# Layer-two partial sums of row blocks 0 to 2 kept transposed in SBUF and turned once

### What is the reference?

```python
# x: 8192 x 64, adj: 8192 x 8192, weights 64 x 64, all float32
x = layernorm(x + (adj @ x) @ W0)
a = adj + eye(n)
dinv = a.sum(axis=1) ** -0.5            # 0 where the degree is 0
x = layernorm(x + (dinv[:, None] * a * dinv[None, :] @ x) @ W1)
```

### What was edited?

A non-final part of layer two of row blocks 0, 1 and 2 has no end and no turn. It becomes a step "keep": VectorE adds the PSUM bank to a buffer of that row block in `held`, with the features still on the partitions. The final part of such a block is added to the same buffer on its way to `agg_sb` (VectorE, where ScalarE copied it), and is turned once. `held` grows from 2 to 5 buffers of 2 KB a partition, and a bank emptied by a keep is waited for through a semaphore of its own. By the plan nine parts turn into keeps: four of block 0, three of block 1, two of block 2; eleven of the twenty layer-two turns stay.

```diff
+KEPT_BLOCKS = 3
 
     def end(layer, bank, b, final=False):
+        if layer == 2 and not final and b < KEPT_BLOCKS:
+            steps.append(("keep", bank, b))
+            return
         turn()
...
 def has_batches(end_step):
     _, layer, bank, b, _ = end_step
-    return b > 0 and (layer == 1 or bank == KEPT)
+    return b > 0 and (layer == 1 or bank == KEPT) or layer == 2 and b < KEPT_BLOCKS
...
-        held = sb("held", [P, 2, COLS])
+        held = sb("held", [P, KEPT_BLOCKS + 2, COLS])
...
+        def held_of(b):
+            return held[:, b if b < KEPT_BLOCKS else KEPT_BLOCKS + b % 2]
...
                     if emptied:
-                        pe.wait_ge(agg_copied, emptied)
+                        pe.wait_ge(agg_copied if emptied[0] == "end" else part_kept, emptied[1])
...
                         dve.wait_ge(halves_turned, 2 * n_end)
-                        dve.wait_ge(combined, b)
+                        if layer == 2 and b < KEPT_BLOCKS:
+                            dve.wait_ge(part_kept, latest_keep[b])
+                        else:
+                            dve.wait_ge(combined, b)
                         v.tensor_tensor(agg_sb[:], banks_ps[:, bank, :],
-                                        agg_sb[:] if layer == 1 else held[:, b % 2], ALU.add
+                                        agg_sb[:] if layer == 1 else held_of(b), ALU.add
                                         ).then_inc(agg_copied, 1)
                     n_end += 1
+                elif step[0] == "keep":
+                    _, bank, b = step
+                    n_keep += 1
+                    dve.wait_ge(chunk_used, n_stream)
+                    if b in latest_keep:
+                        dve.wait_ge(part_kept, latest_keep[b])
+                    elif b:
+                        dve.wait_ge(combined, b)
+                    if b or b in latest_keep:
+                        kept = v.tensor_tensor(held_of(b), banks_ps[:, bank, :], held_of(b), ALU.add)
+                    else:
+                        kept = v.tensor_copy(held_of(b), banks_ps[:, bank, :])
+                    kept.then_inc(part_kept, 1)
+                    latest_keep[b] = n_keep
```

More of the change, by code:

```diff
@@ L223, in place_banks @@
 def place_banks(plan):
-    parts, ends, latest, emptied = [], 0, {}, {}
+    parts, ends, keeps, latest, emptied = [], 0, 0, {}, {}
     for step in plan:
@@ L229, in place_banks @@
             bank = step[2]
-            parts.append([bank not in latest, False, emptied.pop(bank, 0)])
+            parts.append([bank not in latest, False, emptied.pop(bank, None)])
             latest[bank] = parts[-1]
@@ L236, in place_banks @@
             latest.pop(step[2])[1] = True
-            emptied[step[2]] = ends
+            emptied[step[2]] = ("end", ends)
+        elif step[0] == "keep":
+            keeps += 1
+            latest.pop(step[1])[1] = True
+            emptied[step[1]] = ("keep", keeps)
     return parts
@@ L341, in two_layers @@
         agg_copied = sem("agg_copied")
+        part_kept = sem("part_kept")
         halves_turned = sem("halves_turned")
@@ L584, in _ @@
                     for q in range(2):
-                        nc.scalar.copy(held[quarter(q), b % 2],
+                        nc.scalar.copy(held_of(b)[quarter(q)],
                                        banks_ps[quarter(P1[1]), D_BANK[1], :]
@@ L707, in combine @@
                 for nth, (to, of, bank, where) in enumerate(folds):
-                    for layer, into in enumerate((agg_sb, held[:, b % 2])):
+                    for layer, into in enumerate((agg_sb, held_of(b))):
                         last = nth == len(folds) - 1 and layer == 1
@@ L783, in turned @@
                 dve.wait_ge(out_ready, n_final)
-            n_stream = n_direct = n_end = n_turn = n_one = n_final = 0
+            n_stream = n_direct = n_end = n_turn = n_one = n_final = n_keep = 0
+            latest_keep = {}
             for step in plan:
```

### What did one profiled run look like?

The page is one execution under the profiler, slowest core; times in us unless marked ns, Lnnn a source line. Parts: engine busy times, 40 slices in busy tenths (PEclk is TensorE's granted clock), DMA queues, the critical chain, the costliest instruction groups (busy, mean ns, idle before and its releaser), DMA issues.

```text
span 923.8 us, 17688 instructions
## 1 busy us (share of the span) xinstructions
PE 892.3 (97%) x8032; PEld 286.1 (31%) x8032; DVE 524.9 (57%) x903; ACT 51.0 (6%) x113; POOL 0.2 (0%) x4
## 2 busy tenths in 40 slices
PE   7998799899999999999999999999999999999996
PEld 4332233223333333333333333333323233333331
DVE  3100341545548653864759748588864977763553
ACT  2100000000000000000100010000010000000121
POOL 0000000000000000000000000000000000000000
PEclk9999999999999999999999999999999999999998
DMA  9999999999999989999899996999969999999995
GB/s 380 421 421 421 421 420 420 421 420 422 419 387 422 420 341 384 403 420 422 320 410 415 372 418 256 409 396 392 388 265 397 400 382 396 391 414 421 420 423 209
DMA packets 50619, 362.09 MB, mean 392 GB/s; under 512 B 5616, under 2 KB 5744, under 8 KB 6768
## 3 DMA queue, kind: packets, MB, share of 16 engines
q1 hardware_dynamic: 49392, 358.86, 95.3%
q10 hardware_dynamic: 1152, 2.10, 0.6%
HBM read 358.84 MB, written 2.10 MB: 391 GB/s over the span
## 4 chain that ended last, share of the span: by engine, by line
PE 80%; DMA 13%; DVE 5%; ACT 1%; issue 1%; DVEq 0%; ACTq 0%
PE banks_ps L423 75%; DMA slots<-adj_chunks 13%; PE banks_ps L414 3%; DVE agg_sb L711 2%; DVE held L711 2%; PE banks_ps L487 1%; PE banks_ps L493 1%; ACT held L585 0%; ACT agg_sb L582 0%; DVE work L758 0%; DMA work<-params 0%; DVE g L769 0%; DVE agg_sb L805 0%; DVE work L766 0%; DVE g L781 0%
## 5 line engine op out<-in xcount | busy, mean ns | idle before, releaser
L423 PE MATMUL banks_ps<-slots,yz 128*32 128x512 f32 x5952 | 708.7, 594 | 15.6 <-DMA slots<-adj_chunks 11.3
L423 PEld LDWEIGHTS banks_ps<-slots,yz 128*32 128x32 f32 x5952 | 206.1, 110 | 418.3 <-issue 383.2
L423 PE MATMUL banks_ps<-slots,mixes 128*32 128x512 f32 x1792 | 252.8, 594 | 0.0
L693 DVE TENSOR_TENSOR slots<-slots 128x1024 f32<-128x1024 f32 x56 | 68.5, 1223 | 112.9 <-PE banks_ps L423 112.7
L423 PEld LDWEIGHTS banks_ps<-slots,mixes 128*32 128x32 f32 x1792 | 71.8, 110 | 168.5 <-issue 162.5
L711 DVE TENSOR_TENSOR agg_sb<-agg_sb,banks_ps 32x512 f32<-32x512 f32 x56 | 38.4, 686 | 71.9 <-ACT held L585 70.4
L698 DVE TENSOR_TENSOR slots<-slots 128x1024 f32<-128x1024 f32 x56 | 68.6, 1225 | 1.9
L696 DVE TENSOR_TENSOR slots<-slots 128x1024 f32<-128x1024 f32 x56 | 68.6, 1225 | 1.9
L694 DVE TENSOR_TENSOR slots<-slots 128x1024 f32<-128x1024 f32 x56 | 68.2, 1218 | 0.0
L727 DVE TENSOR_TENSOR g<-banks_ps,g 128x512 f32<-128x512 f32 x8 | 5.5, 691 | 90.7 <-PE banks_ps L493 90.7
L711 DVE TENSOR_TENSOR held<-held,banks_ps 32x512 f32<-32x512 f32 x56 | 38.3, 684 | 1.8
(11 more groups left out here) (62 smaller groups left out, 180.8 us busy)
## 6 DMA issues: line engine op xcount, KB each, us to landing
slots<-adj_chunks SPq DMA_DIRECT2D x340, 1024.0 KB, 11.2
slots<-xT_parts SPq DMA_DIRECT2D x2, 1024.0 KB, 5.9
out<-g ACTq DMA_DIRECT2D x8, 256.0 KB, 7.3
work<-params SPq DMA_DIRECT2D x1, 224.0 KB, 2.7
```

The lines of the kernel that those rows point to most:

```text
L423: return pe.matmul(banks_ps[quarter(q), bank, :], stationary, moving, start=first, stop=last)
L693: v.tensor_tensor(a22, a21, a22, ALU.add).then_inc(quads_summed, 1)
```

### How fast was the old version?

| what | value |
|---|---|
| time, median of 3 | 925.59 us (925.38 to 925.68) |
| the profiled execution | 925.62 us, span 923.8 us, granted clock 0.995 |
| PE busy | 892.3 us, 97% |
| DVE busy | 524.9 us, 57% |
| ACT busy | 51.0 us, 6% |
| DMA | 362.09 MB, mean 392 GB/s |
| chain that ended last | PE 80%, DMA 13%, DVE 5%, ACT 1% |

### What was predicted before the run?

The prediction took TensorE as the limit, busy 49 to 50 of every 50 us. Seven turns count in full, 4.1 us, the last two, 1.2 us, perhaps not: 4.6 us taken, 921.0 us, range 919.8 to 923.0.

### What happened to the run time?

Faster: a run takes 1.0% less time than it did.

The changed kernel takes 916.33 us (median of 4, 915.65 to 916.81) against 925.62 us (median of 4, 925.38 to 925.68): 9.29 us less, ratio 0.990, 95% interval 0.9887 to 0.9913. The prediction was 921.0 us, 919.8 to 923.0.

The account below looks back on a forecast made before the run.

Parts of the forecast that it names:

- Nine turns of 0.59 us are 5.3 us of TensorE: Layer-two turns from 201 to 796 us: each is four transposes in TensorE's chain of waits; removing nine saves 5.3 us.
- VectorE and ScalarE have time to spare, so what they lose is worth nothing by itself: At the removed turns: VectorE's 1.7 us per turn, replaced by one 692 ns addition, and ScalarE's 586 ns copies gain nothing.
- The last two turns, 1.2 us, may only turn into a wait for data: Near the end, where loads form the chain: removing the last two turns may gain nothing of their 1.2 us.
- A DMA share of 1.00 from 700 us on: Sign for the end: loads have no room from about 700 us, and the last 28.96 us are a load chain.
- No new wait for a bank, and the final parts hide behind two steps: At the keeps: bank free after 0.69 instead of 0.59 us, no new wait; final parts of blocks 0 to 2 hidden.
- The way to slower, keeps that VectorE reaches late, 927.5 us: At the keeps: nine new TensorE waits for a bank, 0.8 us each, cost 7.2 us against 5.3 gained; slower 0.04.

### Why was the prediction right in direction and half in size?

The main cause of the measured 9.3 us is the nine turns that TensorE no longer does, 6.5 us (9 x 0.72 us), and beside it the end of three waits of about 1 us each, 3.1 us, that TensorE had behind the fold of row blocks 4, 5 and 6. The sum is 9.6 us, which is what the profiled span fell by. (The fold is the plan's `combine`: ScalarE and VectorE gather the products of the seven-product scheme in `agg_sb` and `held`, and TensorE can turn the layer-one result only after it.) The prediction sized the turns at 5.3 us, left the waits out, and took 0.7 us off for a possible wait for data at the end. Either error alone took the time out of the range, which begins at 919.8 us: 6.5 us without the waits give 919.1 us, and 5.3 us with them 917.2 us.

- **Nine turns of 0.59 us are 5.3 us of TensorE.** The mechanism was right, the size too small: 6.5 us in place of 5.3 us. Two stretches with the same matmuls, one with a turn more, differ by 0.72 us (86.62 against 85.90 us). The chain's 0.59 us is what passes from the start of the four transposes to the start of the next matmul; it leaves out what they hold up ahead of them. TensorE's timeline in the kernel before:

```profile
281.52 1.04 PE L423 MATMUL banks_ps<-slots,mixes 128*32 128x512 f32 x8
282.49 0.66 PE L487 MATMUL banks_ps<-work,agg_sb 128*128 128x128 f32 x4
283.08 1.92 PE L423 MATMUL banks_ps<-slots,yz 128*32 128x512 f32 x16
```

Four quarter-width matmuls of 0.59 us run side by side, and such groups start 0.43 us apart, so each overlaps the next. The last group ahead of the turn starts at 281.95 us, and the first full-width transpose 0.54 us behind it, when that group is nearly through. With the 0.59 us that is 1.13 us from group to group in place of 0.43, 0.70 of the 0.72 us. The Trainium skill, page "TensorEngine Tiling (Array Packing)", section "Key Properties", says that a change of tiling mode drains TensorE; the late start of the transposes agrees with it, though no run here isolates it.
- **VectorE and ScalarE have time to spare, so what they lose is worth nothing by itself.** This is the step that failed. It judged by the engines' share of busy time, 57% and 6%, and not by the one stretch in which they set TensorE's pace. Three parts ended one step before a fold; the fold's first copies waited for their turn, because both use `agg_sb`, and their four VectorE operations (1.84 us) stood between the fold and the addition that TensorE waits for. TensorE stood idle for 2.9 us in three such places; by the stretches between turns they cost 3.1 us. With every turn kept and only those three moved ahead of the fold the kernel was 2.8 us faster (922.64 against 925.45 us). With only those three parts kept it was 5.4 us faster, with only the six others kept 3.6 us, and the three waits stayed, 3.2 us. With all nine kept and the fold two use steps later the waits were back at 3.2 us and the time rose from 916.33 to 919.23 us. The rows of before had two signs of it. In the window from 650 to 700 us TensorE was busy for 49.05 us, and the missing 0.95 us is the third of the waits, which ends at 692.8 us. And in the chain of waits VectorE and ScalarE had 5% and 1%, after the change 1% and 0%. That share shows the place, not the price: 5% is some 46 us, and the gain there was 3.1 us.
- **The last two turns, 1.2 us, may only turn into a wait for data.** They did not. After 200 us TensorE waits 0.2 us for loads in both kernels, and the load chain at the end took 29.0 us as before, started 9.7 us earlier. A DMA share of 1.00 from 700 us on was no sign that the loads set the end: they kept up with a TensorE that came 9.7 us sooner.
- **No new wait for a bank, and the final parts hide behind two steps.** Right: nothing waits for the keeps, and TensorE has no new entry among its waits.
- **The way to slower, keeps that VectorE reaches late, 927.5 us.** It did not occur: TensorE has no wait for a bank emptied by a keep.

Left open: with the six parts kept and three turned, the first of the three waits was 1.28 us in place of 0.96 us, since ScalarE's first copy started 0.4 us after the turn's end rather than 0.1 us. Nothing in the trace says why.

### What carries over to other kernels?

The worth of taking work off a half-idle engine is read at the places where the busy engine waits for it: follow each such wait back, and count what stands in program order ahead of the operation that ends it. A shared buffer such as `agg_sb` makes such an order without any data passing between the two jobs. Here moving three turns by one step, with no work removed, was worth 2.8 us, almost a third of the whole change. And the price of an instruction between unlike ones is taken from two stretches that differ by it, not from its own row.

### What did the runs show of the hardware?

A group of four full-width 128x128 float32 transposes, 273 ns each in the trace (median; 272 to 330), costs TensorE 0.72 us in a stream of 32-column matmuls: 86.62 us against 85.90 us with one such group less, and the same 85.90 us (260.47 to 346.37 us) in the kernel with six of the nine parts kept. The Trainium skill, page "TensorE: Matmul & The Clock Gate", part "PE-mode transpose", gives about 275 ns for a 128x128 transpose of bf16 within a kernel; the float32 ones of this trace are close to it with 273 ns. Neither figure shows the cost of going over from quarter-width matmuls and back.
